# Four graph layers on one core: the bias of a layer moved from GpSimd's add on the residual to VectorE's copy out of PSUM, with new orders of work

### Which function is being tuned?

```python
def gat_layer(x, mask, W, a_src, a_dst, bias, concat):
    xl = (x @ W).reshape(B, N, H, F)
    asrc = jnp.einsum('bnhf,hf->bnh', xl, a_src)
    adst = jnp.einsum('bnhf,hf->bnh', xl, a_dst)
    e = jax.nn.leaky_relu(asrc[:, :, None, :] + adst[:, None, :, :], NEG_SLOPE)
    e = jnp.where(mask[..., None], e, NEG_INF)
    attn = jax.nn.softmax(e, axis=1)
    out = jnp.einsum('bsdh,bshf->bdhf', attn, xl)
    ...
    return out + bias
...
h = jax.nn.elu(gat_layer(x, mask, W1, att_src1, att_dst1, b1, concat=True))
h = gat_layer(h, mask, W2, att_src2, att_dst2, b2, concat=False)
...
h = jnp.maximum(_layernorm(x, axis=-1), 0.0)
x = x + _L0_gnn_ref(h, L0_gnn_W, L0_gnn_a, adj)
h = jnp.maximum(_layernorm(x, axis=-1), 0.0)
x = x + _L1_gnn_ref(h, adj, L1_gnn_Wq, L1_gnn_Wk, L1_gnn_Wv, L1_gnn_Wo)
h = jnp.maximum(_layernorm(x, axis=-1), 0.0)
x = x + _L2_gnn_ref(adj, h, L2_gnn_W1, ..., L2_gnn_W2, L2_gnn_att_src2, L2_gnn_att_dst2, L2_gnn_b2)
h = jnp.maximum(_layernorm(x, axis=-1), 0.0)
x = x + _L3_gnn_ref(h, adj, ...)
```

### What does the change do?

The bias row `b2` gets two zero columns beside its 256. GpSimd's step "b2" is gone, and with it the wait of ad3 for it. The step pjE3 moves from ScalarE, where it was a copy, to VectorE, where it adds the bias while it copies. GpSimd's step dn waits for each head's scores and not for the last alone. All order tables are replaced, and the spare transposes with them: 167 before, 137 after. In graph 0 the masks stand ahead of the first normalisation on GpSimd, and "mt", which turns them on TensorE, ahead of the first hT0.

```diff
-        b2_bc = sb("b2_bc", [P, D])
+        b2_bc = sb("b2_bc", [P, D + 2])
...
         TIMES = {
             "PE": (
...
-                ("tz2_0", 568.72), ("s2_1", 572.36), ("s2_0", 576.54), ("pj3", 578.86), ("rw3", 583.89),
...
+                ("tz2_0", 595.97), ("s2_1", 599.38), ("s2_0", 602.33), ("pj3", 605.71), ("rw3", 609.5),
...
         SPARE_TURNS = {
-            ("hT0", 0): 50, ("pj0", 0): 11, ("hT0", 1): 4, ("ou0", 1): 15, ("hT1", 0): 9, ("tz0", 0): 9, ("tz1", 0): 3,
-            ("tz2b", 29): 4, ("ou3", 29): 3, ("pj3", 30): 15, ("tz2_0", 31): 6, ("tz3b", 30): 5, ("rw4", 31): 33,
-           
+            ("mt", 0): 46, ("hT0", 0): 11, ("mt", 2): 9, ("hT1", 0): 4, ("tz0", 0): 10, ("tz1", 0): 5, ("hT2", 0): 8,
+            ("hT2", 31): 4, ("s2_1", 30): 3, ("pj3", 30): 5, ("tz2_1", 31): 3, ("rw3", 31): 4, ("rw4", 31): 13,
+            ("tz3b", 31): 12,
         }
...
+            op.memset(b2_bc[:, D:D + 2], 0.0)
...
                 elif name == "dn":
-                    pool.wait_ge(dve_steps[s], at["z1_7", g])
+                    for h in range(HEADS1):
+                        pool.wait_ge(dve_steps[s], at[f"z1_{h}", g])
                     open_diagonal(s, mask_n[s])
...
-                elif name == "b2":
-                    pool.wait_ge(rows_in, 16 * 5)
-                    pool.wait_ge(pool_steps[s], at["nm2", g])
-                    op.tensor_tensor(x_run[s][:], x_run[s][:], b2_bc[:].unsqueeze(1).to_broadcast([P, T, D]),
-                                     ALU.add).then_inc(pool_steps[s], 1)
...
                 elif name == "rw3":
-                    pe.wait_ge(act_steps[s], at["pjE3", g])
+                    pe.wait_ge(dve_steps[s], at["pjE3", g])
...
-                elif name in ("pjE0", "pjE3"):
-                    act.wait_ge(pe_steps[s], at["pj0" if name == "pjE0" else "pj3", g])
-                    made = fn(val[s][:, :, 0:D + 2], both("pj0" if name == "pjE0" else "pj3", g)[:, :, 0:D + 2], ACT.Copy)
+                elif name == "pjE0":
+                    act.wait_ge(pe_steps[s], at["pj0", g])
+                    made = fn(val[s][:, :, 0:D + 2], both("pj0", g)[:, :, 0:D + 2], ACT.Copy)
...
+                elif name == "pjE3":
+                    dve.wait_ge(rows_in, 16 * 5)
+                    dve.wait_ge(ident_made, 4)
+                    dve.wait_ge(pe_steps[s], at["pj3", g])
+                    made = v.tensor_tensor(val[s][:, :, 0:D + 2], both("pj3", g)[:, :, 0:D + 2],
+                                           b2_bc[:].unsqueeze(1).to_broadcast([P, T, D + 2]), ALU.add)
...
                 elif name in ("ad3", "ad4"):
-                    if name == "ad3":
-                        dve.wait_ge(pool_steps[s], at["b2", g])
```

More of the change, by code:

```diff
@@ L120, in four_graph_layers @@
         TIMES = {
[27 rows of a table removed]
-        }
-        START = (0.0, 38.38, 77.3, 115.92, 154.1, 193.01, 231.45, 270.05, 308.72, 347.24, 385.85, 424.45, 463.05,
-            501.6, 540.19, 578.74, 617.34, 655.98, 694.51, 733.07, 771.7, 810.23, 848.84, 887.42, 925.9, 964.69,
-            1002.97, 1041.6, 1080.07, 1118.39, 1157.13, 1195.77)
[27 rows of a table added]
+        }
+        START = (0.0, 38.38, 77.29, 115.91, 154.09, 193.0, 231.45, 270.04, 308.76, 347.27, 385.89, 424.51, 463.13,
+            501.69, 540.28, 578.82, 617.47, 656.11, 694.64, 733.22, 771.88, 810.42, 849.02, 887.59, 926.13, 964.91,
+            1003.19, 1041.83, 1080.3, 1118.62, 1157.36, 1195.99)
         OWN = {
[123 rows of a table removed]
[123 rows of a table added]
         }
         SPARE_TURNS = {
-            ("hT0", 0): 50, ("pj0", 0): 11, ("hT0", 1): 4, ("ou0", 1): 15, ("hT1", 0): 9, ("tz0", 0): 9, ("tz1", 0): 3,
-            ("tz2b", 29): 4, ("ou3", 29): 3, ("pj3", 30): 15, ("tz2_0", 31): 6, ("tz3b", 30): 5, ("rw4", 31): 33,
+            ("mt", 0): 46, ("hT0", 0): 11, ("mt", 2): 9, ("hT1", 0): 4, ("tz0", 0): 10, ("tz1", 0): 5, ("hT2", 0): 8,
+            ("hT2", 31): 4, ("s2_1", 30): 3, ("pj3", 30): 5, ("tz2_1", 31): 3, ("rw3", 31): 4, ("rw4", 31): 13,
+            ("tz3b", 31): 12,
         }
@@ L425, in _ @@
             weight(w2_sb[:, :, 0:D], w2, w2_in)
-            for dst, src in ((b1_bc[:], b1), (b2_bc[:], b2), (w3_bc[:, 0, :], w_dst3), (w3_bc[:, 1, :], w_src3),
+            for dst, src in ((b1_bc[:], b1), (b2_bc[:, 0:D], b2), (w3_bc[:, 0, :], w_dst3), (w3_bc[:, 1, :], w_src3),
                              (b3_bc[:], b3)):
```

### What did one profiled run look like?

One profiled execution on the slowest core, in us unless ns is written; L12 is line 12 of the kernel. 1 busy time (PEld: TensorE's weight loads), 2 busy tenths in 40 slices (PEclk: granted clock), 3 DMA queues, 4 the chain that ended last, 5 costly groups with the idle time before them and its releaser, 6 DMA issues.

```text
span 1265.9 us, 26610 instructions
## 1 busy us (share of the span) xinstructions
PE 1234.8 (98%) x8295; PEld 1022.5 (81%) x8295; DVE 996.0 (79%) x4024; ACT 1011.6 (80%) x2785; POOL 914.4 (72%) x1870
## 2 busy tenths in 40 slices
PE   7899999999999999999999999999999999999987
PEld 6677888888888888888888888888888887888775
DVE  3577788787888788888778888888888877888865
ACT  3798787888888888888888888888888887878852
POOL 6677777868778778777777877877877778676641
PEclk9999999999999999999999999999999999999999
DMA  6001111110111110111111011110001120100000
GB/s 212 1 26 35 35 43 43 43 28 17 43 43 43 43 35 18 34 43 43 43 43 24 20 43 43 43 43 26 10 35 43 35 67 10 34 27 19 17 26 34
DMA packets 43580, 47.84 MB, mean 38 GB/s; under 512 B 11184, under 2 KB 38960, under 8 KB 43440
## 3 DMA queue, kind: packets, MB, share of 16 engines
q1 hardware_dynamic: 43440, 46.15, 12.7%
HBM read 37.62 MB, written 8.52 MB: 36 GB/s over the span
## 4 chain that ended last, share of the span: by engine, by line
PE 82%; DVE 7%; ACT 5%; POOL 3%; issue 1%; DMA 1%; DVEq 0%; ACTq 0%; POOLq 0%
PE ps L565 13%; PE ps L577 12%; PE ps L630 8%; PE ps L695 8%; PE ps L686 8%; PE ps L586 7%; PE ps L672 7%; PE ps L643 5%; PE ps L659 4%; PE ps L622 4%; PE ps L608 4%; PE ps L571 2%; DVE z L862 2%; ACT z L797 2%; POOL z L494 1%
## 5 line engine op out<-in xcount | busy, mean ns | idle before, releaser
L494 POOL TENSOR_SCALAR z<-z,rec 128x256 f32<-128x256 f32 x768 | 360.4, 489 | 137.0 <-DVE rec L941 122.1
L797 ACT ACTIVATE z<-z,neg_max 128x256 f32<-128x256 f32 x512 | 253.3, 499 | 32.2 <-DVE neg_max L930 31.8
L565 PE MATMUL ps<-ident,z 128*128 128x128 f32 x1792 | 237.3, 274 | 3.6 <-POOL z L494 2.6
L565 PEld LDWEIGHTS ps<-ident,z 128*128 128x128 f32 x1792 | 205.1, 141 | 26.7 <-POOL z L494 4.3
L930 DVE CUSTOM_DVE_ANT_0 z<-ps,mask_n 128x256 f32<-128x256 f32 x512 | 185.4, 417 | 50.8 <-PE ps L643 46.4
L862 DVE CUSTOM_DVE_ANT_0 z<-pT,mask_t 128x256 f32<-128x256 f32 x256 | 147.3, 632 | 2.6 <-DMA pT<-passing 2.6
L784 ACT ACTIVATE pT<-ps 128x1024 f32<-128x1024 f32 x128 | 129.6, 1017 | 24.5 <-PE ps L659 12.6
L791 ACT ACTIVATE z<-z,neg_max 128x256 f32<-128x256 f32 x256 | 126.4, 498 | 0.7
L586 PE MATMUL ps<-val,pT 128*128 128x259 f32 x512 | 123.1, 384 | 2.9 <-ACT pT L809 2.9
L672 PE MATMUL ps<-w_sb,hT 128*128 128x260 f32 x512 | 123.1, 384 | 1.5 <-ACT hT L746 1.3
L695 PE MATMUL ps<-w_sb,pT 128*128 128x258 f32 x512 | 118.8, 385 | 3.0 <-DVE pT L975 2.8
(11 more groups left out here) (88 smaller groups left out, 2643.4 us busy)
## 6 DMA issues: line engine op xcount, KB each, us to landing
pT<-passing SPq DMA_DIRECT2D x32, 512.0 KB, 4.6
x_in<-in_x SPq DMA_DIRECT2D x32, 256.0 KB, 5.1
qkT<-in_adj SPq DMA_DIRECT2D x32, 256.0 KB, 2.7
out<-x_run SPq DMA_DIRECT2D x32, 256.0 KB, 4.2
w_sb<-in_L_gnn_W SPq DMA_DIRECT2D x3, 256.0 KB, 6.3
w_sb<-in_L_gnn_W SPq DMA_DIRECT2D x1, 512.0 KB, 8.0
passing<-cols SPq DMA_DIRECT2D x32, 4.0 KB, 2.1
pT<-in_L_gnn_a SPq DMA_DIRECT2D x2, 128.0 KB, 5.2
```

Of the source, the lines that this page charges most:

```text
L494: made = op.tensor_scalar(z[s][:, h % 4, t, :], z[s][:, h % 4, t, :], factor(h, t), 0.0, ALU.mult, ALU.add)
L565: done = tr(halves(b)[:, m, t * P:(t + 1) * P], z[s][:, h % 4, t, m * P:(m + 1) * P], ident[:])
L797: made = fn(z[s][:, h % 4, t, :], z[s][:, h % 4, t, :], ACT.Exp, scale=-1.0, bias=neg_max1[s][:, h, t:t + 1], accum_out=sum1[s][:, h, t:t ...
```

### How fast was the old version?

| | before |
|---|---|
| median of 3 executions | 1269.2 us (1267.56 to 1269.25) |
| profiled execution | 1267.8 us |
| its span | 1265.9 us |
| TensorE (PE) busy | 1234.8 us, 98% |
| ScalarE (ACT) busy | 1011.6 us, 80% |
| VectorE (DVE) busy | 996.0 us, 79% |
| GpSimd (POOL) busy | 914.4 us, 72% |
| chain that ended last | PE 82%, DVE 7%, ACT 5%, POOL 3%, issue 1%, DMA 1% |

### What was predicted before the run?

The prediction took TensorE to bound the kernel, with gains only at the ends: 3 us less idle time, less 0.1 us for a longer last chain, so 1269.2 - 2.9 = 1266.3 us, range 1262.0 to 1271.0.

### What happened to the run time?

Run time stayed within half a per cent, up by 0.22%.

| | before | changed |
|---|---|---|
| median of 7 executions each | 1268.35 us (1267.31 to 1270.35) | 1271.22 us (1269.11 to 1273.03) |
| ratio, 95% interval | | 1.0022 [1.0013, 1.0031] |
| profiled execution, span | 1267.8, 1265.9 us | 1269.11, 1267.4 us |

A forecast was written before the change was run, and what follows sets the result against it.

The forecast's parts named there:

- TensorE bounds the middle, and nothing is won or lost there: Middle, 150 to 1150 us: no change counted, VectorE going from 996 to about 1018 us busy, under TensorE's 1235.
- The costs of the moved work: GpSimd loses 32 adds, 40.9 us; ScalarE 32 copies, 19.1 us; VectorE gains 32 adds of 683 ns, 21.9 us.
- Only the order counts, and 30 spare transposes fewer mean 3 us less idle time: At the ends: 30 fewer spare transposes are 4.0 us of TensorE time, three quarters counted as saved idle time, 3 us.
- The rival named, that VectorE answers late once pjE3 stands in its queue: VectorE's late answers to TensorE lose 0.1 us per graph over 32 graphs, 3.2 us, giving 1272.4 us; chance of slower 0.19.

### Why was the prediction wrong?

The forecast was 1266.3 us, 2.9 us faster, and the kernel became 2.9 us slower (ratio 1.0022 [1.0013, 1.0031]).

**Main cause.** The first five graphs lose 5.0 us of TensorE time to waits: the sum of the third block of graph 5 starts at 315.09 us instead of 310.05, and that distance stays to graph 20. The largest part is a single step of the new order. The mask of graph 2 is turned on TensorE at 24 us but copied out on ScalarE at 49 us, which holds one of the eight PSUM banks. The transposes of graph 0 (tz0, tz1) are then dealt banks that ScalarE frees late, and TensorE idles 1.85 us at 38.5 us and 1.11 us at 42.6 us. With only this step moved back to where it was, both waits were gone, graph 5 came 2.85 us earlier, and the kernel took 1268.12 us, ratio 1.0002 [0.9993, 1.0011] to the kernel before. Of the whole kernel's time the step is worth less than the medians say: 1.1 us where runs with a clock of 1.0 are compared (1269.07 and 1267.96 us), 1.5 us where the others are (1271.54 and 1270.08 us). What makes the remaining 2.2 us of the start wasn't isolated. Waits for the add itself are little of it: TensorE waited 0.4 us for it in the whole changed kernel. The Trainium skill, "Perfetto Trace Analysis", section "Optimizing Tensor Performance", says that independent matmul groups should rotate through different banks so that the copying out of one overlaps the next; this case's traces agree, with the 1.85 us wait that came with the shared bank and went with it.

**TensorE bounds the middle, and nothing is won or lost there.** Right: 37.44 us a graph in both kernels, TensorE 200.00 us busy of 200. But the prediction's reason doesn't carry it, so that it came out was luck. It compared busy sums (VectorE 996 + 22 us against TensorE's 1235). With the new code and all the old order tables a graph took 38.43 us and the kernel 1316.95 us, though VectorE had the same 22 us more. It is the new order that pays for the move.

**The costs of the moved work.** Right: 689 ns an add against 683 forecast, 22.0 us in all.

**Only the order counts, and 30 spare transposes fewer mean 3 us less idle time.** This step failed. It took the spare transposes for a measure of idle time, in one sum for the whole kernel. All 30 together took 3.2 us less (22.2 to 19.0), and TensorE's idle time didn't fall but rose by 5.2 us, from 31.1 to 36.3. For the start, 8 fewer stand beside 5.0 us more. The prediction had no term for the start, although the diff moved the masks of graphs 0 and 2 there. And a spare transpose that stands behind a wait for a bank fills nothing: 5.1 us of idle time stand right ahead of them in the changed kernel, 2.2 us before, of which 2.1 us in both are the wait for the identity at the very beginning. For the end the sum came out: behind graph 20, 22 fewer took 2.2 us less with the idle time unchanged (16.6 us against 16.5), and the kernel makes up 3.5 us there. Most of the rest, 1.5 us, is the granted clock in the profiled run before: ahead of the last but one graph's projection its TensorE waited 2.60 us, the clock then fell to a mean of 0.57 for 4 us, and the projection took 5.23 us. In the changed kernel the wait is 0.22 us and the projection takes 3.75. No other run of the kernel before shows whether the clock falls there each time.

**The rival named, that VectorE answers late once pjE3 stands in its queue.** It named the right danger at the wrong size and for the wrong order. In the changed kernel it costs nothing in the middle. With all the old order tables it is what happens: the projection of a graph had ended at 498.98 us, VectorE was busy with steps that stand ahead of the add and started it at 500.70 us, and TensorE idled 0.85 us for it. From 300 to 900 us such waits come to some 0.75 us a graph, and a graph takes 1.0 us more, ten times the 0.1 us that the prediction put down. In the new order the add starts 0.3 us behind the projection's end, and TensorE doesn't wait. While the pipeline filled and drained, VectorE also stood waiting for the projection there, nine times for 2.7 us; that kernel lost 10.6 us up to graph 5, and how much of it is these waits wasn't followed. With the old code in the new order ScalarE waited 2.36 us in such a place, TensorE then 2.94 us for another graph's copy, and the kernel took 1288.02 us, 16 us more than with the new code; how much of the 16 us is the copy and how much GpSimd's add on the residual, which was back too, wasn't separated.

**The granted clock.** At equal clock the changed kernel is 2.1 us slower than the one before. The rest of the difference of the medians is that 11 of its 13 runs list a clock below 1.0 against 10 of 25 before, and such a run is about 2.4 us longer. In one of them TensorE fell to the lower level behind an idle stretch of 2.12 us in the first 15 us, where the kernel before has a wait of 0.92 us. But with the mask step moved back the kernel has the same 2.12 us and listed a lower clock in only 3 of 11 runs. So the changed kernel does list a lower clock more often, and which of its waits brings that isn't shown. The Trainium skill, "TensorE: Matmul & The Clock Gate", Part 1, says that the same kernel differs from run to run in how much of its start runs at the lower level, depending on the phase at which it begins; the traces agree as far as they go, in that the same 46 transposes took 6.87 us in one run and 8.00 in another.

What the new order of the last graphs is worth by itself wasn't measured: put into the kernel before, its rows made 1300.02 us, beside old rows and with the old code.

### What carries over to other kernels?

Before a copy out of PSUM moves to another engine, read more than its duration. Ask what stands ahead of it in the new stream, which makes it late, and what stands behind it, which it makes late where it waits. In a kernel with fixed orders the order and the placing of work are one design: judge the start, the middle and the end each by the same instruction of the same graph in both traces, and look for steps that fill a buffer long before its reader comes.

### What did the runs show that was not expected?

Five kernels that ran rows of one order with the other code, or beside rows of the other order, took 1288 to 1326 us, 21 to 58 us more than the kernel before on the same chip, a part of it at a lower granted clock (0.983 to 0.997 in the mean of their runs, against 0.998 or more in the runs before). Moving one four-matmul step by a dozen places in TensorE's order, with its spare transposes, took 2.85 us off the start. And behind the same wait of 2.12 us near the beginning, the same projection took 3.27 us in one run, in a stretch with a granted clock of 0.58, and 1.98 us in another at full clock.
